# General path for long memories: one flag and one branch at the end of every engine's program, in place of two flags and two branches inside it

**Profile.** The page is one execution under the profiler, slowest core; times in us unless marked ns, Lnnn a source line. Parts: engine busy times, 40 slices in busy tenths (PEclk is TensorE's granted clock), DMA queues, the critical chain, the costliest instruction groups (busy, mean ns, idle before and its releaser), DMA issues.

```text
span 126.5 us, 1112 instructions; the slowest of 8 cores (122.9 to 126.5 us)
## 1 busy us (share of the span) xinstructions
PE 91.4 (72%) x247; PEld 40.8 (32%) x251; DVE 101.2 (80%) x178; ACT 59.7 (47%) x113; POOL 70.1 (55%) x99
## 2 busy tenths in 40 slices
PE   4999999847890089997396396608576902999991
PEld 2436335313530042332232132204312102476660
DVE  0444777879006999999999999999499999999942
ACT  2204257989898800789960018990898000000000
POOL 3141968265000598973495993769993034776500
PEclk9996899999999559999779859995996555699999
DMA  2784000038791000038996000004000000000002
GB/s 54 187 200 167 1 0 2 15 109 254 75 236 38 0 0 0 3 48 122 143 348 224 14 0 0 0 3 148 23 8 0 0 0 0 0 0 0 0 0 83
DMA packets 6074, 7.93 MB, mean 63 GB/s; under 512 B 2092, under 2 KB 3587, under 8 KB 6060
## 3 DMA queue, kind: packets, MB, share of 16 engines
q1 hardware_dynamic: 5752, 7.39, 23.9%
q10 hardware_dynamic: 308, 0.39, 1.0%
HBM read 7.47 MB, written 0.31 MB: 62 GB/s over the span
## 4 chain that ended last, share of the span: by engine, by line
DVE 33%; PE 29%; issue 28%; ACT 6%; POOL 1%; DVEq 0%; ACTq 0%; POOLq 0%
PE y L1210 9%; DVE ring L1015 8%; DVE bu L996 7%; DVE w_decay L1005 5%; PE bu L1124 5%; PE bu L1078 3%; DVE win_sum L892 2%; DVE dt L1042 2%; PE post_bank L1221 1%; PE pre_bank L1221 1%; PE bu L1141 1%; ACT ring L729 1%; DVE win_sum L875 1%; DVE hid L1021 1%; PE spread L1093 1%
## 5 line engine op out<-in xcount | busy, mean ns | idle before, releaser
L663 POOL TENSOR_TENSOR hc<-ring,C_all 128x512 f32<-128x512 f32 x31 | 39.0, 1271 | 35.2 <-DVE ring L1015 35.1
L1210 PE MATMUL y<-hc,early_s 128*128 128x512 f32 x64 | 39.1, 719 | 3.6 <-POOL hc L663 2.8
L1015 DVE TENSOR_TENSOR_SCAN ring<-ring,w_decay,bu 128x512 f32<-128x512 f32 x32 | 39.4, 1257 | 1.8 <-ACT ring L729 1.8
L996 DVE TENSOR_TENSOR bu<-dtu,spread 128x512 f32<-128x512 f32 x32 | 20.3, 678 | 7.4 <-issue 7.4
L1093 PE MATMUL spread<-split_BC,pick 128*128 128x512 bf16 x12 | 5.7, 477 | 22.9 <-DVE bu L996 22.7
L729 ACT ACTIVATE ring<-dt,early_s 128x512 f32<-128x512 f32 x32 | 20.8, 709 | 0.6 <-issue 0.5
L1210 PEld LDWEIGHTS y<-hc,early_s 128*128 128x128 f32 x64 | 13.8, 229 | 10.8 <-issue 5.5
L1093 PEld LDWEIGHTS spread<-split_BC,pick 128*128 128x128 bf16 x16 | 1.5, 99 | 34.6 <-DVE bu L996 33.6
L1005 DVE TENSOR_TENSOR_SCAN w_decay<-w_decay,w_input 128x228 f32<-128x228 f32 (+3 forms) x8 | 11.1, 1432 | 0.0
L721 ACT ACTIVATE w_decay<-dt,early_s 128x56 f32<-128x56 f32 (+7 forms) x32 | 10.2, 399 | 0.0
L583 POOL TENSOR_TENSOR w_input<-w_dtu,B_deep 128x264 f32<-128x264 f32 (+4 forms) x5 | 7.5, 1495 | 0.0
(11 more groups left out here) (182 smaller groups left out, 144.1 us busy)
## 6 DMA issues: line engine op xcount, KB each, us to landing
C_all<-BC_rows SPq DMA_DIRECT2D x8, 512.0 KB, 7.3
late_s<-late SPq DMA_DIRECT2D x1, 704.0 KB
B_near<-BC_rows SPq DMA_DIRECT2D x1, 392.0 KB, 6.9
B_deep<-BC_rows SPq DMA_DIRECT2D x1, 300.0 KB, 5.8
x_tok<-x SPq DMA_DIRECT2D x1, 256.0 KB, 4.7
out<-x_tok SPq DMA_DIRECT2D x2, 128.0 KB, 1.8
B_near<-BC_rows SPq DMA_DIRECT2D x1, 224.0 KB, 5.5
early_s<-early ACTq DMA_DIRECT2D x1, 192.0 KB, 4.2
```

The costliest lines, as they stand in the source:

```text
L663: pool.tensor_tensor(hc[:, k % HC_SLOTS, :], ring[:, k % RING, :], C_all[:, n % C_SLOTS, :], ALU.mult).then_inc(S["hc_done"], 1)
L996: dve.tensor_tensor(bu[h][:, :], dtu[:, h, :], spread[n % 2][:, :], ALU.mult).then_inc(S["bu_done"], 1)
L1015: dve.tensor_tensor_scan(ring[:, k % RING, :], ring[:, k % RING, :], bu[h][:, :], enters, ALU.mult, ALU.add).then_inc(S["h_done"], 1)
L1210: pe.matmul(y[k % DC][:, :], ident, hc[:, k % HC_SLOTS, :], start=False, stop=False, skip_group_check=True).then_inc(S["hc_used"], 1)
```

**Old kernel.**

| | before |
|---|---|
| timed runs, us | 130.5, 130.55, 127.59 |
| median, us | 130.5 |
| profiled execution, us | 128.3 |
| its span, slowest core (core 4), us | 126.5 |
| spans of the 8 cores, us | 122.9 to 126.5 |
| busy: TensorE, VectorE, ScalarE, GpSimd, us | 91.4, 101.2, 59.7, 70.1 |
| chain that ended last: VectorE, TensorE, issue | 33%, 29%, 28% |
| busy share of the DMA engines, in tenths, slices from 28.5, 31.6, 34.8, 37.9 us | 8, 7, 9, 1 |

**Reference program.**

```python
def step(h, inp):
    dt_t, u_t, B_t, C_t = inp
    dA = jnp.exp(dt_t[..., None] * A)
    h = dA * h + (dt_t * u_t)[..., None] * B_t[:, None, :]
    y_t = jnp.einsum('bds,bs->bd', h, C_t)
    return (h, y_t)
...
    y = ys.transpose(1, 0, 2)
    y = y + u_c * D
    y = y * jax.nn.silu(z)
    out = jnp.einsum('bld,ed->ble', y, W_out)
...
    x = L0_attn_x
    xn = _layernorm(x, axis=-1)
    x = x + _L0_attn_ref(xn, ...) + _L0_ffn_ref(xn, ...)
```

**Modification.** One test of all states at the end.

The early test (window sums, exponents and flag of the near states) is left out, with its branch. All 16 states are tested once, after step 15: eight disjoint segment sums of dt are put into a PSUM bank, a scan with restart columns adds them up into a second bank, and exponents and the flag follow. The general path, where it is asked for, now recomputes the whole memory after the normal output is stored, and stores a corrected output; each engine's branch stands behind all its other work. TensorE's second gate product waits for the flag, whose bank it fills. Buffers for the old path are dropped; the new one reuses others. The diff, with the parts of the general path on the other engines left out:

```diff
@@ -105,14 +105,15 @@
 
 
 
-PE_AT = {'x_dbl': 2, 'dt0': 4, 'dt1': 4, 'ffn0': 7, 'ffn1': 8, 'ffn2': 12, 'ffn3': 12, 'shared': 12, 'flag1': 14, 'gatesT': 16, 'gate0': 17, 'earlier': 17, 'gate1': 18, 'gate2': 20, 'gate3': 20, 'experts': (23, 24, 26, 28)}
-ACT_AT = {'window1': 5, 'logits': 4, 'silu': 5, 'x_dbl': 10, 'dt': 13, 'window2': 15, 'gelu': 17, 'gates': 18, 'window3': 19, 'gatesT': 20, 'earlier': 31}
-DVE_AT = {'route': 5, 'dt': 13, 'sums': 14, 'flag1': 17, 'gate': (21, 21, 22, 23)}
+PE_AT = {'x_dbl': 2, 'dt0': 4, 'dt1': 4, 'ffn0': 7, 'ffn1': 8, 'ffn2': 12, 'ffn3': 12, 'shared': 12, 'flag': 15, 'gatesT': 16, 'gate0': 17, 'gate1': 18, 'gate2': 20, 'gate3': 20, 'experts': (23, 24, 26, 28)}
+ACT_AT = {'window1': 5, 'logits': 4, 'silu': 5, 'x_dbl': 10, 'dt': 13, 'window2': 15, 'gelu': 17, 'gates': 18, 'window3': 19, 'gatesT': 20}
+DVE_AT = {'route': 5, 'dt': 13, 'sums': 15, 'flag': 18, 'gate': (21, 21, 22, 23)}
 POOL_AT = {'window1': 2, 'window2': 5, 'gating': 11, 'dt': 14, 'window3': (15, 16, 17, 18, 19)}
 DEEP_ROWS_AT = 4
 
 
-EARLIER_STEP = 20
+AGAIN_PRODUCTS = ["xT", "conv0", "conv1", "x_dbl", "dt0", "dt1"]
+WIDTHS = sorted(set(WIN))
 ROUTE_PARTS, POOL_PARTS = 7, 7
@@ -178,11 +179,10 @@
         number = sb("number", [P, TT, NE], I32)
         wsum = sb("wsum", [P, TT])
 
-        win_sum = sb("win_sum", [P, DC, NS])
-        exponent = sb("exponent", [P, DC, NS])
+        restart = sb("restart", [P, DC * len(WIDTHS)])
         asked = sb("asked", [P, DC, NS])
         ones = sb("ones", [P, 1])
-        flag = sb("flag", [1, 2], I32)
+        flag = sb("flag", [1, 1], I32)
 
         w_conv = sb("w_conv", [P, KCONV, DI])
         conv_w_all = sb("conv_w_all", [P, KCONV * DI])
@@ -288,177 +288,180 @@
...
+        def again_sp(sp):
+            sp.wait_ge(S["stored"], HALVES * 16)
+            for c in range(AGAIN):
                 if c:
+                    sp.wait_ge(e["filled"], again_product(c - 1, "xT"))
                 sp.dma_start(e_x, x_rows[:, c * TT:(c + 1) * TT, :]).then_inc(e["x_in"], 16)
+                sp.wait_ge(e["drained"], again_product(c, "x_dbl"))
+                sp.dma_start(e_rows[:, c * T:(c + 1) * T], e_x_dbl[0:2 * NS, :]).then_inc(e["rows_out"], 16)
                 sp.wait_ge(e["rows_out"], (c + 1) * 16)
+            for m in range(NS):
+                if m:
+                    sp.wait_ge(e["input"], DC * m)
+                sp.dma_start(e_B, e_rows[m:m + 1, :].broadcast_to([P, SEQ])).then_inc(e["B_in"], 16)
+                if m:
+                    sp.wait_ge(e["hc"], DC * m)
+                sp.dma_start(e_C, e_rows[NS + m:NS + m + 1, SEQ - T:].broadcast_to([P, T])).then_inc(e["C_in"], 16)
+            sp.wait_ge(e["out_done"], 1)
+            sp.dma_start(out_rows[:, :, :], x_tok[:, TILES - TT:, :]).then_inc(e["stored"], 16)
+            sp.wait_ge(e["stored"], 16)
+
...
+        def again_dve(dve):
+            dve.wait_ge(S["stored"], HALVES * 16)
...
...
-        def where_asked(eng, r, part):
-
-            eng.wait_ge(S["flag_set"], r + 1)
-            wanted = eng.value_load(flag[0:1, r:r + 1], min_val=0, max_val=P)
+            for h in range(DC):
+                pe.matmul(y[h][:, :], diag_D[:, h, :], u[:, h, OWN], start=True, stop=False, skip_group_check=True)
+            for n in range(STEPS):
+                pe.wait_ge(e["hc"], n + 1)
+                pe.matmul(y[n % DC][:, :], ident, e_hc, start=False, stop=False, skip_group_check=True).then_inc(e["summed"], 1)
+            for h in range(DC):
+                pe.wait_ge(e["changed"], h + 1)
+                for n in range(TT):
+                    tok = slice(n * P, (n + 1) * P)
+                    ins = pe.matmul(bu[0][:, tok], e_gated[:, h, tok], w_o_s[:, h, :], start=(h == 0 and n == 0),
+                                    stop=False, skip_group_check=True)
+            ins.then_inc(e["refilled"], 1)
+
+        def where_asked(eng, part):
+
+            eng.wait_ge(S["flag_set"], 1)
+            wanted = eng.value_load(flag[0:1, 0:1], min_val=0, max_val=P)
             with eng.If(wanted > 0):
-                part(eng, r)
+                part(eng)
 
         block = ctx.enter_context(nc.Block())
@@ -506,7 +509,6 @@
 
             spread_C(0)
             spread_B_near(slice(len(GROUPS[0]), NS - DEEP_STATES), "B_near_in1")
-            where_asked(sp, 0, earlier_sp)
             for j in range(2, NS // PAIR):
                 if j == DEEP_ROWS_AT:
                     sp.wait_ge(S["post_drained"], post("x_dbl"))
@@ -516,12 +518,12 @@
                         sp.dma_start(B_deep[:, BD_AT[s]:BD_AT[s] + WIN[s]],
                                      BC_rows[NS - 1 - s:NS - s, OWN0 - WIN[s]:OWN0].broadcast_to([P, WIN[s]])).then_inc(S["B_deep_in"], 16)
                 spread_C(j - 1)
-            where_asked(sp, 1, earlier_sp)
             spread_C(NS // PAIR - 1)
             for half in range(HALVES):
                 tiles = slice(half * TT // HALVES, (half + 1) * TT // HALVES)
                 sp.wait_ge(S["last_done"], half + 1)
                 sp.dma_start(out_rows[:, tiles, :], x_tok[:, TILES - TT + tiles.start:TILES - TT + tiles.stop, :]).then_inc(S["stored"], 16)
+            where_asked(sp, again_sp)
             sp.wait_ge(S["stored"], HALVES * 16)
 
         @block.gpsimd
@@ -562,6 +564,9 @@
                 for s in GROUPS[DEEP]:
                     pool.memset(buf[:, :, AT[s]:AT[s] + 1], 0.0).then_inc(S["consts"], 1)
             pool.memset(gates[:, :, NE:NE + 1], 1.0).then_inc(S["consts"], 1)
+            pool.memset(restart[:, :], 1.0).then_inc(S["consts"], 1)
+            pool.wait_ge(S["consts"], N_CONSTS - 2)
+            pool.memset(restart[:, :].rearrange("p (h w) -> p h w", h=DC)[:, :, 0:1], 0.0).then_inc(S["consts"], 1)
             pool.iota(number[:, :, :], [[0, TT], [1, NE]], base=0, channel_multiplier=0).then_inc(S["consts"], 1)
             pool.wait_ge(S["weights_in"], 16)
             pool.wait_ge(S["chan_in"], 16)
@@ -633,10 +638,7 @@
             pool.wait_ge(S["w_dtu_done"], 1)
             pool.wait_ge(S["B_near_in0"], 16)
             window_inputs(0)
-            where_asked(pool, 0, earlier_pool)
             for k in range(STEPS):
-                if k == EARLIER_STEP:
-                    where_asked(pool, 1, earlier_pool)
                 if k == POOL_AT["dt"]:
                     pool.wait_ge(S["deep_dt"], 1)
                     pool.wait_ge(S["pre_drained"], pre("conv1"))
@@ -790,7 +793,6 @@
             window_decays(0, 1)
             act.wait_ge(S["dt_done"], 3)
             decay(1)
-            where_asked(act, 0, earlier_act)
             for k in range(2, STEPS):
                 for g in range(1, len(GROUPS)):
                     if k == ACT_AT["window%d" % g]:
@@ -866,44 +867,31 @@
 
 
 
-            def widths(r):
-                return [g[-1] for g in GROUPS[:NEAR_GROUPS]] if r == 0 else list(GROUPS[DEEP])
-
-            def part_sum(r, n):
-                first = widths(r)[n]
-                inner = WIN[widths(r)[n - 1]] if n else WIN[widths(0)[-1]] if r else 0
-                dve.tensor_reduce(win_sum[:, :, first], dt[:, :, OWN0 - WIN[first]:OWN0 - inner], AX.X, ALU.add).then_inc(S["sum_done"], 1)
-
-            def window_sums(r):
-                states = e_states(r)
-                lo, hi = min(states), max(states) + 1
-                done = NEAR_GROUPS * r
-                dve.wait_ge(S["sum_done"], done + len(widths(r)))
+            def window_sums(k):
+
+                dve.wait_ge(S["h_done"], k + 1)
+                seg = bu[0][:, 0:DC * len(WIDTHS)].rearrange("p (h w) -> p h w", h=DC)
+                whole = bu[1][:, 0:DC * len(WIDTHS)].rearrange("p (h w) -> p h w", h=DC)
+                exponent = bu[0][:, T - DC * NS:].rearrange("p (h s) -> p h s", h=DC)
+                for n, w in enumerate(WIDTHS):
+                    inner = WIDTHS[n - 1] if n else 0
+                    dve.tensor_reduce(seg[:, :, n], dt[:, :, OWN0 - w:OWN0 - inner], AX.X, ALU.add).then_inc(S["sum_done"], 1)
+                dve.wait_ge(S["sum_done"], len(WIDTHS))
+                dve.tensor_tensor_scan(bu[1][:, 0:DC * len(WIDTHS)], restart[:, :], bu[0][:, 0:DC * len(WIDTHS)], 0.0,
+                                       ALU.mult, ALU.add).then_inc(S["sum_whole"], 1)
+                dve.wait_ge(S["sum_whole"], 1)
                 dve.wait_ge(S["A_done"], 2)
-
-                def adds(n):
-                    return NEAR_GROUPS + n if r else n
-
-                for n, s in enumerate(widths(r)):
-                    if adds(n):
-                        before = widths(r)[n - 1] if n else widths(0)[-1]
-                        if adds(n) > 1:
-                            dve.wait_ge(S["sum_whole"], adds(n) - 1)
-                        dve.tensor_tensor(win_sum[:, :, s], win_sum[:, :, s], win_sum[:, :, before], ALU.add).then_inc(S["sum_whole"], 1)
-                for n, s in enumerate(widths(r)):
```

(186 more changed lines are left out.)

49 lines of the change are left out of this document (18 added, 31 removed).

**Predicted.** VectorE was taken to set the pace; gains of 10.4 us, less 1 us for late inputs and 0.5 to 1 us for end jumps, net about 8.7 us, giving 120.5 us from a median of 130.5 (lowest 127.59); range 117 to 124.5.

**Outcome.** The kernel now needs 6.6% less time.

The kernel after takes 119.69 us (median of 4 runs, 119.55 to 119.91); the ratio to the kernel before is 0.9345, with a 95% interval of 0.9278 to 0.9413. The change makes it faster. The two runs of the kernel before at 130.5 and 130.55 us fell into a slower state of the chip, and the ratio sets only its runs of 127.59 and 128.6 us against those of the kernel after.

A forecast was written before the change was run, and what follows sets the result against it.

The forecast's parts named there:

- The idle 7.02 us: VectorE before its first input term: idle because its program arrives late behind the jumped-over path; removing the jump gains 7.0 us.
- The fetch was slow because broadcasts filled the DMA engines: Behind VectorE's first jump: DMA engines 7 to 9 tenths busy with broadcasts; the idle time ends as load falls to 1 tenth.
- The early test's 1.4 us: Ahead of VectorE's first input term: early sums, exponents, flag and some waiting for the flag go, about 1.4 us gained.
- The single test at step 15: On VectorE: eight segment sums, one short scan and eight exponent products take about 3.4 us for 4.9, 1.5 us less.
- The second jump, at step 20: On VectorE at step 20: this jump hid under other waits, so removing it gains at most 0.5 us.
- Late decays or broadcasts: Around scan 5 and GpSimd: ScalarE's decay or the broadcasts may come a little late, a loss of 1 us.
- The jumps at the end: At the kernel's end: every engine jumps, SyncE while stores land and VectorE just before, a loss of 0.5 to 1 us.
- The strongest rival to the forecast: Straight code is starved too, returning 7 us, and end jumps cost another 7 us: about 134 us; chance of slower 0.03.

**Why the prediction was right, and which of its terms were not.**

The prediction was 120.5 us, in a range of 117 to 124.5 us, and the kernel takes 119.69 us. **The main cause of the gain is VectorE's first jump over the old general path.** With that jump alone left out of the kernel before, the time falls from 128.61 to 121.92 us, a ratio of 0.9484, while the whole change has 0.9345. With a jump over 138 instructions (those of the program's listing, separate waits not counted) put back alone into the kernel after, the time is 128.07 us; with one over a single instruction at the same place it is 121.40 us.

1. *The idle 7.02 us are the program arriving late behind the jump, and they go with it.* Right. In the kernel before, VectorE's branch ends at 31.79 us, and its next instruction comes at 38.81 us. In the kernel with the long jump put back it is 7.54 us, with the short one 0.16 us. So at this place it is not the branch that costs, but the distance of its target. That VectorE waits for its program is read from this and from packets of the program that start between 36.3 and 38.9 us, just before VectorE goes on; the trace does not name the engine that a packet is for. The Trainium skill, page "Runtime: NRT & Kernel Launch", section "Instruction fetch mechanics", says that instructions are fetched ahead purely in sequence, and that a taken branch to a target outside the two pages held at that time must wait until a DMA has fetched the target's page. The long and the short jump of these runs, 7.54 and 0.16 us, agree.

2. *The fetch was slow because broadcasts filled the DMA engines.* Right for about half of it. In the kernel before with the C broadcasts and the second B broadcast held back until VectorE's first input term, 3.00 us remained behind the branch on the slowest core (7.02 us before), and 3.4 to 3.9 us of idle time on all eight, where it had been 5.3 to 8.9 us. By the means, 3.7 of 6.9 us stay without any broadcast, and 3.2 us come with the broadcasts.

3. *The early test's 1.4 us go.* Nearly right. VectorE's first input term starts 8.24 us earlier on the slowest core; less the 7.02 us, 1.2 us are left for the test and its flag. By the means over the eight cores it starts 7.6 us earlier, and 6.5 us of that is the time behind the branch, which leaves 1.0 us. No run left out the early test alone.

4. *The single test at step 15, in place of the second one, saves 1.5 us.* Slightly small: from first sum to last comparison it is 4.87 us before and 2.97 us after, 1.9 us. The scan for all running sums (0.20 us) in place of five dependent additions (2.90 us) makes the difference; three more sums and three more products cost less than 0.7 us together.

5. *The second jump, at step 20, costs at most 0.5 us.* Right for the jump: VectorE's next instruction came 0.24 us after that branch. The wait of 1.76 us for ScalarE's decay at 89 us, which followed, is gone too in the kernel after. In its place stands a new one of 0.76 us at 76 us, behind the writing of the flag (done at 75.93 us); it too ends with a decay of ScalarE, which runs from 75.89 to 76.59 us, after ten decays for the last windows. Between the first input term and the last addition 2.19 us are won in all.

6. *Late decays or broadcasts take 1 us back.* This did not come. VectorE is busy for 34.12 of the 34.13 us between 30.67 and 64.80 us. ScalarE's silu block ends at 39.20 us in place of 40.5 us, mostly since two idle times of ScalarE ahead of that block's end, 0.51 and 0.53 us, are gone. The fifth and sixth scans run from 40.03 us without a wait.

7. *The jumps at the end cost 0.5 to 1 us.* Under-sized: leaving them out takes the time from 119.55 to 118.12 us, 1.43 us. SyncE's jump was hidden under the stores, as forecast: on all eight cores of the kernel after, SyncE goes on 0.02 us after the last landing. The term missed two things. VectorE's branch at 114.43 us is followed by 2.94 us of nothing, much like the 3.00 us with the broadcasts held back, and on all eight cores VectorE goes on after the last landing, 3.9 to 4.3 us after the start of its last addition. And the stores land late: the last landing is seen 3.2 to 4.0 us after that start, against 2.2 us before and 2.2 to 2.4 us with the jumps left out. The late landings are the larger part. In the kernel with the long jump put back, VectorE's last jump is followed by only 0.51 us, and yet the span ends 3.6 to 4.4 us after the start of the last addition, against 4.2 to 4.6 us in the kernel after and 2.6 to 2.8 us without the jumps. Between the last addition and the end of the span packets of the program moved in every kernel with jumps at the end, and none in the kernel without them.

That the sum came out so close is in part luck. The errors of points 3 and 7 on one side and of points 4 and 6 on the other cancel: a net gain of 8.7 us was forecast, and the spans of the slowest cores differ by 8.8 us. The forecast time also rests on the level that it starts from. The 8.7 us were taken off a level between the median of 130.5 us and the lowest run of 127.59 us; from the median alone they would have given 121.8 us. The strongest rival to the forecast, that the 7 us would come back in straight code and at the end, has nothing for it: straight code showed no such gap, and the end took 1.43 us. What the whole change gains beyond the first jump, a ratio of 0.9345 against 0.9484, is put down to the two tests by their times in the traces, and no run separates it.

**What to carry to other kernels.**

A branch that is always taken over code that never runs can be the costliest instruction of a kernel; look for idle time of "issue" directly behind a branch, and see whether the engine is the one that sets the pace. Keep the jump short, or put the rare path at the end of the program; here that brought its price from 6.6 us down to 1.4 us. Do not put it where broadcasts fill the DMA engines. Even at the end it is not free: with jumps there, the final stores landed 0.6 to 1.0 us later.

**What the runs showed of the hardware that was not expected.**

- Only one of the ten jumps of the kernel before stalled. On the slowest core the next instruction behind the first jumps of the other engines came after 0.06 us (TensorE, over 49 instructions), 0.13 us (SyncE, 40), 0.14 us (GpSimd, 73) and 0.43 us (ScalarE, 109); behind VectorE's second, over 108, after 0.24 us. On four other cores GpSimd's took 0.7 to 1.8 us, but the instruction there is a wait for a broadcast. VectorE's first jump goes over 184, and jumps over 138 cost 2.94 us at the end of the kernel after and 7.54 us when put back ahead of step 0. Separate waits are not in these counts, so they are no exact limit, and the place in the program matters too: with the long jump put back ahead of step 0, the same 138 at the end cost VectorE only 0.51 us on all eight cores. What sets this is open.
- Without broadcasts the price of the stall hardly depends on the place: 3.0 to 3.6 us behind the branch at 30 us with the broadcasts held back, and 2.9 to 3.3 us at the end of the kernel after, on the eight cores of each. Behind broadcasts it is 4.9 to 8.5 us in the kernel before, and 4.1 to 7.5 us with the long jump put back.
- Stores of 128 KB landed later with jumps at the end of the program. On the same chip their median on the eight cores is 2.4 to 2.8 us with the five jumps and 1.8 to 1.9 us without them. In the kernel after, three packets of the program start between the last addition and the end of the span. Which engine's packet stands before which store was not separated.
